# A decoder layer: the turned similarities taken by transposes of an SBUF copy in place of a second product

## What was changed

VectorE copies each 128x512 bank of similarities to a new SBUF tile `sims`. ScalarE's exponential reads that tile and waits for the copy. `similarity_turned` transposes the tile by TensorE (four transposes of 128x128 for each call) in place of multiplying again. The copies of batch 0 stand in VectorE's program in step 11, before and after the reciprocal of the first unit; those of batch 1 behind expert 0.

```diff
+        sims = sb("sims", [P, QT, K])
...
             def sim_exponential(t):
                 act.wait_ge(const_ready, 3)
-                act.wait_ge(sim_psum, t + 1)
+                act.wait_ge(sims_ready, t + 1)
                 if t >= QT:
                     act.wait_ge(mask_ready, t - QT + 1)
-                nc.scalar.activation(expn[:, t % QT], bank_cross[t % QT][:, :], ACT.Exp, scale=nab[:, 0:1],
+                nc.scalar.activation(expn[:, t % QT], sims[:, t % QT], ACT.Exp, scale=nab[:, 0:1],
                                      bias=nab[:, 1:2]).then_inc(expn_ready, 1)
...
             def similarity_turned(q):
                 b, c2 = q // 2, q % 2
-                pe.wait_ge(expn_ready, q + 1)
+                pe.wait_ge(sims_ready, QT * (b + 1))
                 for i in range(2):
                     c = 2 * c2 + i
-                    last = nc.tensor.matmul(bank_cross[c2][:, i * S:(i + 1) * S], ctxT[:, b, c * P:(c + 1) * P],
-                                            xnT[:, b * S:(b + 1) * S], start=True, stop=True)
+                    for g in range(QT):
+                        last = nc.tensor.transpose(bank_cross[c2][:, i * S + g * P:i * S + (g + 1) * P],
+                                                   sims[:, g, c * P:(c + 1) * P], ident[:, :])
                 last.then_inc(simT_psum, 1)
...
+            def copy_similarity(t):
+                dve.wait_ge(sim_psum, t + 1)
+                if t >= QT:
+                    dve.wait_ge(expn_ready, QT)
+                    dve.wait_ge(simT_psum, 2)
+                nc.vector.tensor_copy(sims[:, t % QT], bank_cross[t % QT][:, :]).then_inc(sims_ready, 1)
...
                 if i == 11:
                     add_normalised(0)
+                    copy_similarity(0)
                 if i < STEPS:
                     reciprocal(2 * i)
+                if i == 11:
+                    copy_similarity(1)
...
                 if n == 0:
                     add_normalised(1)
                     add_biases(0, BIASED)
+                    copy_similarity(2)
+                    copy_similarity(3)
```

More of the change, by code:

```diff
@@ L187, in decoder_layer @@
         sim_psum = sem("sim_psum")
+        sims_ready = sem("sims_ready")
         expn_ready = sem("expn_ready")
```

## The computation

```python
def _L0_xattn_ref(X, C, sim_alpha, sim_beta):
    K = C.shape[1]
    sim = jax.nn.sigmoid(sim_beta + sim_alpha * jnp.einsum('bkd,btd->bkt', C, X))
    max_idx = jnp.argmax(sim, axis=1)
    mask = jax.nn.one_hot(max_idx, K, axis=1, dtype=sim.dtype)
    sim_out = sim * mask
    agg = jnp.einsum('bkt,btd->bkd', sim_out, X) + C
    denom = jnp.sum(mask, axis=-1, keepdims=True) + 1.0
    out_k = agg / denom
    out = jnp.einsum('bkt,bkd->btd', sim, out_k)
    return X + out
...
    x = x + _L0_attn_ref(_layernorm(x, axis=-1), L0_attn_w_qkv, L0_attn_w_o)
    x = x + _L0_xattn_ref(_layernorm(x, axis=-1), ctx_1024, L0_xattn_sim_alpha, L0_xattn_sim_beta)
    x = x + _L0_ffn_ref(_layernorm(x, axis=-1), ...)    # 8 experts, top 2 by the router, gelu
```

## The kernel as it stood

| | before |
|---|---|
| time, median of 3 runs | 160.59 us (160.43 to 160.74) |
| the profiled execution: its own time, its span | 160.63 us, 158.8 us |
| TensorE matmuls busy (granted clock 1.0) | 154.0 us, 97% of the span |
| VectorE, ScalarE, GpSimd busy | 87.7, 87.4, 62.0 us |
| chain that ended last | TensorE 93% |

### One profiled run, no edit

One profiled execution on the slowest core, in us unless ns is written; L12 is line 12 of the kernel. 1 busy time (PEld: TensorE's weight loads), 2 busy tenths in 40 slices (PEclk: granted clock), 3 DMA queues, 4 the chain that ended last, 5 costly groups with the idle time before them and its releaser, 6 DMA issues.

```text
span 158.8 us, 3245 instructions
## 1 busy us (share of the span) xinstructions
PE 154.0 (97%) x1127; PEld 125.5 (79%) x1127; DVE 87.7 (55%) x268; ACT 87.4 (55%) x246; POOL 62.0 (39%) x110
## 2 busy tenths in 40 slices
PE   6899999999999999999999999999999999999994
PEld 6755666666678777566687988889999999999993
DVE  1478667667774377489777364519644535241113
ACT  3017767655666267866745649485733543435530
POOL 1536977878874264565924400134600100000000
DMA  4999422299000000000000000000000001000001
GB/s 116 232 258 349 109 70 66 42 274 284 5 0 0 4 0 0 0 0 4 2 0 0 4 2 0 4 0 0 0 4 0 0 4 33 0 0 6 0 0 33
DMA packets 15503, 7.57 MB, mean 48 GB/s; under 512 B 7256, under 2 KB 14464, under 8 KB 15488
## 3 DMA queue, kind: packets, MB, share of 16 engines
q1 hardware_dynamic: 15216, 7.24, 17.7%
q10 hardware_dynamic: 272, 0.13, 0.3%
HBM read 7.11 MB, written 0.26 MB: 46 GB/s over the span
## 4 chain that ended last, share of the span: by engine, by line
PE 93%; DMA 2%; DVE 1%; ACT 1%; issue 1%; POOL 0%; ACTq 0%; POOLq 0%
PE bank L712 18%; PE bank L545 11%; PE bank L560 11%; PE bank L574 10%; PE bank L533 8%; PE bank L692 5%; PE bank L694 5%; PE bank L693 5%; PE bank L590 4%; PE bank L515 4%; PE bank L616 2%; PE bank L625 2%; PE bank L648 2%; DMA xr<-x 2%; PE bank L638 1%; PE bank L639 1%
## 5 line engine op out<-in xcount | busy, mean ns | idle before, releaser
L381 ACT ACTIVATE probs<-bank,nmax 128x256 f32<-128x256 f32 x64 | 29.8, 476 | 21.4 <-DVE nmax L862 21.4
L293 POOL TENSOR_SCALAR probs<-probs,rden 128x256 f32<-128x256 f32 x64 | 29.8, 478 | 26.6 <-DVE rden L867 26.6
L431 ACT ACTIVATE hid<-bank,b1s 128x256 f32<-128x256 f32 x64 | 25.1, 476 | 19.0 <-PE bank L694 19.0
L712 PE MATMUL bank<-w,hid 128*128 128x128 f32 x256 | 31.2, 276 | 0.0
L712 PEld LDWEIGHTS bank<-w,hid 128*128 128x128 f32 x256 | 29.9, 192 | 0.7 <-issue 0.5
L862 DVE TENSOR_REDUCE nmax<-bank 128x2 f32<-128x512 f32 x32 | 20.6, 685 | 9.5 <-PE bank L545 9.4
L389 ACT ACTIVATE probsT<-bank 128x512 f32<-128x512 f32 x32 | 19.1, 596 | 10.4 <-PE bank L560 10.4
L1007 DVE SCALAR_TENSOR_TENSOR xr<-bank,wgt,xr 128x128 f32<-128x128 f32 x32 | 9.8, 346 | 21.2 <-PE bank L712 21.1
L560 PEld LDWEIGHTS bank<-ident,probs 128*128 128x128 f32 x128 | 14.5, 142 | 8.1 <-issue 5.8
L560 PE MATMUL bank<-ident,probs 128*128 128x128 f32 x128 | 20.1, 280 | 0.4 <-ACT probsT L389 0.2
L692 PE MATMUL bank<-xThi,w1hi 128*128 128x256 f32 x64 | 19.7, 307 | 0.0
(11 more groups left out here) (98 smaller groups left out, 214.5 us busy)
## 6 DMA issues: line engine op xcount, KB each, us to landing
w1raw<-L_ffn_W SPq DMA_DIRECT2D x8, 256.0 KB, 3.7
w<-L_ffn_W SPq DMA_DIRECT2D x8, 256.0 KB, 5.1
wqkv<-L_attn_w_qkv SPq DMA_DIRECT2D x4, 256.0 KB, 4.7
wqkv<-L_attn_w_qkv SPq DMA_DIRECT2D x4, 128.0 KB, 3.9
ctx_sb<-ctx SPq DMA_DIRECT2D x1, 512.0 KB, 5.1
wo<-L_attn_w_o SPq DMA_DIRECT2D x1, 512.0 KB, 5.9
out<-xr SPq DMA_DIRECT2D x4, 64.0 KB, 1.5
xr<-x ACTq DMA_DIRECT2D x1, 128.0 KB, 3.1
```

Source lines behind the costliest of these rows:

```text
L293: last = nc.gpsimd.tensor_scalar(probs[:, u % NP, t], probs[:, u % NP, t], rden[:, u, t:t + 1], 1.0, ALU.mult, ALU.mult)
L381: last = nc.scalar.activation(probs[:, u % NP, t], bank_scores[u % NS][:, t * S:(t + 1) * S], ACT.Exp, bias=nmax[:, u, t:t + 1], accum_out ...
L431: last = nc.scalar.activation(hid[:, p % NHID, i], bank_hidden[p % 4][:, i * S:(i + 1) * S], ACT.Gelu, bias=b1s[:, c:c + 1])
L712: last = nc.tensor.matmul(expert_bank(n, g)[:, g * P:(g + 1) * P], hid[:, (2 * n + c // 2) % NHID, c % 2, g * P:(g + 1) * P], w2[:, e, c], ...
```

## Expected

TensorE, busy 97% of the span, was taken to bound the kernel. From 160.6 us, 1.7 saved and stalls of 0.8 and 0.5 added gave 160.2 us, range 159.5 to 160.9.

## Timing with the edit

Change in run time: -0.28%.

| | before | after |
|---|---|---|
| time, median of 20 runs each | 160.43 us (160.28 to 161.08) | 160.03 us (159.79 to 160.59) |
| ratio, 95% interval | | 0.9972 (0.9962 to 0.9982) |
| profiled execution: own time, span | 160.63, 158.8 us | 160.26, 158.4 us |
| TensorE, VectorE, ScalarE busy | 154.0, 87.7, 87.4 us | 152.7, 90.3, 87.2 us |

What follows compares the result with a forecast made beforehand.

Steps and rivals of the forecast that it cites:

- TensorE is the bound: Whole kernel: TensorE is busy 97% of the span in program order, so work removed counts in full and stalls are lost.
- The saving, 1.7 us: Turned similarity product on TensorE: four calls at 0.42 us less each, half in batch 0, half in batch 1.
- First stall, 0.8 us: Batch 0: ScalarE's exponentials wait for VectorE's copy, delaying the copy of turned probabilities that releases TensorE's turn at 67.14 us.
- Second stall, an estimated 0.5 us: Batch 0, following turn: search and row maximum slip 0.8 to 0.9 us; what exceeds ScalarE's 0.34 us slack stalls TensorE.
- Batch 1 without a stall, 0.85 us: Batch 1: TensorE runs experts and VectorE has gaps over 3 us, so no stall and the full 0.85 us saved.
- The way to the other side: Next two attention steps: VectorE's slip persists, stalling TensorE another 0.8 us or more, giving 161.0 us; slower chance 0.20.

## Review

### Why the prediction was right, and where its sizes were off

It forecast 160.2 us and faster; 160.03 us was measured, against 160.43 before. The main cause of the outcome: replacing four turned products by transposes takes 1.76 us of work from TensorE, the engine that bounds the kernel, and 1.20 us of it is given back as waits in batch 0's part. 0.75 us of these are there because ScalarE's exponential now waits for VectorE's copy of the similarities. The other 0.45 us, one and two steps later, are there because TensorE, with less to do, needs ScalarE's copies of turned probabilities sooner than ScalarE has them.

- **TensorE is the bound, so work taken from it counts in full.** Right for batch 1: 0.86 us removed, 0.86 us earlier to the end. Wrong for batch 0, where it holds only while the other engines keep up. With ScalarE's exponential ahead of VectorE's copy, so that the copy held up no engine, batch 0 still kept only 0.28 of the 0.90 us removed: the chain row maximum, exponential, tanh, copy of turned probabilities was nearly as long as TensorE's own work in step 12.
- **The saving, 1.7 us.** Measured 0.42 + 0.48 + 0.86 = 1.76 us; in batch 1 a call of four transposes took 0.44 us against 0.87 for the product.
- **First stall, 0.8 us: ScalarE's exponentials wait for the copy, and its copy of turned probabilities, which TensorE needs, stands behind them.** Measured 0.75 us. With the copies kept and the transposes replaced by the product again the kernel took 0.75 us more than before, and its trace has this stall alone. With the exponential straight behind the product and the copy after it, the stall was gone and the kernel took 159.57 us, 1.1 us below before. So the cost is the order of the two readers, not the 2.8 us of copies on VectorE.
- **Second stall, an estimated 0.5 us: the search for the largest slips, the row maximum behind it too, and what exceeds ScalarE's 0.34 us of slack ahead of the tanh reaches TensorE's next turn.** The path was right and its size too high. The row maximum slipped from 69.72 to 70.44 us (0.63 us without the start's shift, where 0.8 to 0.9 was forecast). ScalarE's exponentials behind it slipped by 0.62 us, but the tanh only by 0.17, so the slack was 0.45 us, and 0.16 us reached ScalarE's copy. The stall was 0.32 us all the same, as the other half of it is TensorE's own saving up to there, 0.15 us, which this wait does not let through; step 13 took 0.13 us more. The prediction's term had only the late copy in it. That TensorE's being early is the other half is shown by the run with the copies kept and the product put back: TensorE comes 0.75 us late to this turn there, and has no second stall at all. With the search for the first token tile moved behind the row maxima of step 12 this wait shrank from 0.46 to 0.18 us, though the kernel took 161.66 us, as the row maximum of step 13 then came late and TensorE waited 1.87 us in that step.
- **Batch 1 without a stall, 0.85 us.** Right, 0.86 us. ScalarE's exponentials there started at 106.21 in place of 105.10 us, 0.7 us later beyond the shift of 0.39, and TensorE did not wait for them.
- **The way to the other side, VectorE's slip persisting for 0.8 us more.** It persisted for 0.13 us and was absorbed in step 13.

Sum by the traces: -1.76 + 0.75 + 0.32 + 0.13 = -0.56 us. The time outside the span grew by 0.14 us (1.80 to 1.94), which leaves -0.42, and 0.40 was measured. The prediction's -0.4 came from stalls sized 0.1 us too high, a saving 0.06 us too low, and nothing for what lies outside the span. These errors cancel, which is luck: by the traces alone it was 0.16 us off.

Two places of the Trainium skill bear on this. "TensorE: Matmul & The Clock Gate", Part 4: PE-mode transpose, says that a 128x128 transpose in bf16 takes about 275 ns in a kernel's context; one record of the float32 transposes here has 273 ns (median of 16). But in a row they start 0.11 us apart (eight in the 0.87 us of batch 1), and that spacing, not the duration, prices the change. "PSUM — Partial Sum Buffer", PSUM bank collisions raise a hardware error, says that two engines may not touch one bank in the same partitions at once, reads included. No run here shows it; by that rule the exponential and the copy of one bank have to be ordered, and one of them waits.

### What to carry to other kernels

When a PSUM bank gets a second reader, put first the one whose engine has the critical work queued behind it: here copy first cost a stall of 0.75 us, exponential first cost none there. Before counting work removed from the bounding engine in full, find the next wait in that stretch and how much slack it has; here the waits of steps 12 and 13 took back 0.45 us, and 0.62 us with the first stall out of the way. Price each place of a change by itself: with batch 0's part alone the kernel was 0.34% slower (0.23% to 0.45%), and with batch 1's part alone 0.33% faster (0.19% to 0.47%).

### What the runs showed of the hardware

- ScalarE's exponential of 128x512 took 812 ns (median of 4) from SBUF and 777 ns from PSUM. The Trainium skill, "VectorE: DVE Perf Modes", The TRN2 errata, gives ScalarE a fixed cost of 224 cycles for an SBUF source and 172 for PSUM; the 52 cycles are an estimated 43 ns at the 1.2 GHz it states, and 35 ns were measured.
- Time less span differs between kernels, mostly by more than between runs of one: 1.75 to 1.84 us in 19 runs of before, 2.13 to 2.20 us in 10 runs with the change in batch 1 alone; with the change in batch 0 alone it was 2.03 to 2.15 us in eight runs and 1.82 in one. What makes it differ was not tried. The differences, up to 0.36 us from the kernel before, were as large as the effect in question, and hid the cost of batch 0's part when the full change was compared with batch 1's part by time.
- The granted clock stayed at 1.00, the level of 2.4 GHz, from 63.5 to 74 us after, although TensorE was busy there for 9.08 of 10.5 us in place of 10.15. So the stalls cost their own length and no slower clock here.
